# State products of linear attention in tiles of 128x32 instead of 64x64

**Profile.** One profiled execution on the slowest core, in us unless ns is written; L12 is line 12 of the kernel. 1 busy time (PEld: TensorE's weight loads), 2 busy tenths in 40 slices (PEclk: granted clock), 3 DMA queues, 4 the chain that ended last, 5 costly groups with the idle time before them and its releaser, 6 DMA issues.

```text
span 638.4 us, 16604 instructions
## 1 busy us (share of the span) xinstructions
PE 589.8 (92%) x6016; PEld 460.8 (72%) x6016; DVE 459.3 (72%) x1183; ACT 284.0 (44%) x689; POOL 225.0 (35%) x336
## 2 busy tenths in 40 slices
PE   0689899999999999999999999999999999999786
PEld 0467677777778777777777777787777778777564
DVE  2268778786868768686877869686786968667753
ACT  0563635445453534546353453645345454534011
POOL 4435352616143252604325260532526062201000
PEclk9989999999999999999999999999999999999989
DMA  5101010202010020201002020200102020000101
GB/s 157 34 1 35 2 35 2 68 2 67 2 50 16 0 66 0 66 0 58 8 4 62 0 66 0 66 0 31 34 0 66 0 66 0 34 1 1 35 2 66
DMA packets 14782, 19.16 MB, mean 30 GB/s; under 512 B 2610, under 2 KB 12707, under 8 KB 14755
## 3 DMA queue, kind: packets, MB, share of 16 engines
q1 hardware_dynamic: 11682, 10.40, 4.8%
q0 software_dynamic: 3072, 8.39, 4.7%
HBM read 10.39 MB, written 8.39 MB: 29 GB/s over the span
## 4 chain that ended last, share of the span: by engine, by line
PE 87%; DVE 6%; issue 3%; DMA 2%; ACT 2%; POOL 1%; POOLq 0%; DVEq 0%; ACTq 0%
PE front L850 14%; PE score L893 11%; PE attn L936 10%; PE score L986 8%; PE attn L947 8%; PE front L864 8%; PE cps L967 5%; PE attn L930 5%; PE front L872 5%; PE score L992 4%; PE front L835 2%; PE front L880 2%; PE attn L907 2%; DMA rows<-table_in,idx 1%; DVE state L596 1%
## 5 line engine op out<-in xcount | busy, mean ns | idle before, releaser
L578 DVE TENSOR_TENSOR probs<-score,causal 128x512 f32<-128x512 f32 x256 | 158.9, 683 | 47.6 <-PE score L893 47.5
L395 POOL TENSOR_TENSOR vz<-vraw,vscale 128x256 f32<-128x256 f32 x64 | 37.7, 622 | 123.1 <-DVE vscale L706 123.1
L936 PE MATMUL attn<-probs,vz 128*32 128x128 f32 x2048 | 70.0, 278 | 4.7 <-DVE state L596 4.7
L893 PE MATMUL score<-qeo,kT 32*128 32x256 f32 x1024 | 73.3, 400 | 0.6 <-issue 0.6
L334 POOL DMA_INDIRECT rows<-table_in,idx x64 | 62.4, 976 | 27.8 <-POOL idx L330 13.1
L365 POOL TENSOR_SCALAR xn<-rows,rstd,nmr 128x256 f32<-128x256 f32 x32 | 17.4, 552 | 149.3 <-DVE nmr L718 140.7
L947 PE MATMUL attn<-wo,attnT 128*128 128x256 f32 x256 | 65.9, 380 | 0.0
L936 PEld LDWEIGHTS attn<-probs,vz 128*32 128x32 f32 x2048 | 53.0, 110 | 16.5 <-issue 16.4
L986 PE MATMUL score<-wbase,yT 128*128 128x256 f32 x256 | 63.2, 382 | 0.0
L893 PEld LDWEIGHTS score<-qeo,kT 32*128 32x128 f32 x1024 | 46.3, 184 | 17.3 <-issue 15.9
L441 ACT ACTIVATE ksq<-front 128x256 f32<-128x256 f32 x64 | 24.6, 385 | 68.5 <-PE front L880 68.5
(11 more groups left out here) (100 smaller groups left out, 1225.3 us busy)
## 6 DMA issues: line engine op xcount, KB each, us to landing
result<-h SPq DMA_DIRECT2D x15, 512.0 KB, 2.8
rows<-table_in,idx POOLq DMA_INDIRECT x64, 2.8
result<-h SPq DMA_DIRECT2D x4, 128.0 KB, 1.8
vraw<-w_vb_in SPq DMA_DIRECT2D x1, 272.0 KB
ksq<-w_q_in SPq DMA_DIRECT2D x1, 256.0 KB, 3.4
ksq<-w_k_in SPq DMA_DIRECT2D x1, 256.0 KB, 4.2
wo<-w_o_in SPq DMA_DIRECT2D x1, 256.0 KB
wbase<-w_base_in SPq DMA_DIRECT2D x1, 256.0 KB
```

Of the source, the lines that this page charges most:

```text
L395: nc.gpsimd.tensor_tensor(v_heads(vz[a.parity], t, 0, PAIRS), v3, s3, ALU.mult) \
L578: nc.vector.tensor_tensor(probs[t % 2][:, g].rearrange("p m e l -> p (m e) l"), score[g][:].rearrange("p m e l -> p (m e) l"), causal[:].u ...
L893: mm = nc.tensor.matmul(score[g][:, m].rearrange("p e l -> p (e l)"), kT[b.parity][rows_, m, t * P:t * P + P], qeo[b.parity][rows_, m, t]. ...
L936: mm = nc.tensor.matmul(oT[GP * g:GP * g + GP, m, :], vz[b.parity][:, t, 4 * m + g, DH * odd:DH * odd + 2 * DH], probs[t % 2][:, g, m, odd ...
```

**Starting point.**

| | before |
|---|---|
| median of 3 runs | 642.25 us |
| profiled execution, its own time | 640.2 us |
| its span, first to last instruction | 638.4 us |
| TensorE matmul (PE) busy | 589.8 us, 92% |
| TensorE weight load (PEld) busy | 460.8 us, 72% |
| VectorE (DVE) busy | 459.3 us, 72% |
| ScalarE (ACT) busy | 284.0 us, 44% |
| GpSimd (POOL) busy | 225.0 us, 35% |
| granted TensorE clock | 0.995 |
| TensorE's share of the chain that ended last | 87% |

**Computes.**

```python
scores = jnp.einsum('blhd,bthd->bhlt', q, k)
scores = scores * beta.transpose(0, 2, 1)[:, :, None, :]
mask = jnp.tril(jnp.ones((L, L), dtype=scores.dtype))
scores = scores * mask
out = jnp.einsum('bhlt,bthe->blhe', scores, v).reshape(B, L, Dm)
return out @ Wo
```

**Patch.** The state matrix of each half becomes 128 wide (8 heads by 16) instead of 64 (4 heads by 16), with zeros off the heads' blocks. The masking reads each sum of 64 columns twice and multiplies it by the mask `headmask`, 128 wide. The state product of a half is then four matmuls with 128 rows contracted and 32 columns of state each, where it was two with 64 rows and 64 columns. The two additions of states work on twice the elements. `HALF` is 64, `GROUPS` is 4, `GP` is 32. `kv` and `b_kv` are as before.

```diff
-        state = sb("state", [P, T - 1, KH, HALF])
+        state = sb("state", [P, T - 1, KH, P])
...
                     nc.vector.tensor_tensor(
-                        state[:].rearrange("p t k g -> p (t k) g"), kv,
-                        quadmask[:].unsqueeze(1).broadcast_to([P, (T - 1) * KH, HALF]), ALU.mult).then_inc(kv_out, 1)
+                        state[:].rearrange("p t k (two g) -> p (t k) two g", two=2),
+                        kv.unsqueeze(2).broadcast_to([P, (T - 1) * KH, 2, HALF]),
+                        headmask[:].rearrange("p (two g) -> p two g", two=2).unsqueeze(1)
+                        .broadcast_to([P, (T - 1) * KH, 2, HALF]), ALU.mult).then_inc(kv_out, 1)
...
                         for m in range(KH):
-                            for g in range(2):
-                                rows_ = slice(HALF * g, HALF * g + HALF)
-                                nc.tensor.matmul(oT[rows_, m, :], state[rows_, t - 1, m, :],
-                                                 qT[b.parity][rows_, m, t * P:t * P + P],
+                            for g in range(GROUPS):
+                                rows_ = slice(GP * g, GP * g + GP)
+                                nc.tensor.matmul(oT[rows_, m, :], state[:, t - 1, m, rows_],
+                                                 qT[b.parity][:, m, t * P:t * P + P],
                                                  start=(m == 0), stop=False, skip_group_check=True)
```

More of the change, by code:

```diff
@@ L109, in build @@
 def build(nc, tokens, table, tok_bias, w_q, w_k, w_vb, bb, w_o, w_base, w_ar, w_b, router_b,
-          ident_in, causal_in, headmask_in, quadmask_in, halves_in, order_in, out):
+          ident_in, causal_in, headmask_in, halves_in, order_in, out):
     from contextlib import ExitStack
@@ L138, in build @@
         headmask = sb("headmask", [P, P])
-        quadmask = sb("quadmask", [P, HALF])
         halves = sb("halves", [P, 2])
@@ L291, in build @@
         loads = [(wvb_raw, w_vb.rearrange("(k p) m -> p k m", p=P)), (causal[:], causal_in),
-                 (headmask[:], headmask_in), (quadmask[:], quadmask_in), (halves[:], halves_in),
+                 (headmask[:], headmask_in), (halves[:], halves_in),
                  (bbeta[:], bb.partition_broadcast(P)),
@@ L1099 @@
         "headmask": (head[:, None] == head[None, :]).astype(np.float32),
-        "quadmask": (head[:, None] % 4 == np.arange(HALF)[None, :] // DH).astype(np.float32),
         "halves": (head[:, None] % 2 == np.arange(2)[None, :]).astype(np.float32),
```

**Estimate beforehand.** TensorE's order and waits were taken to bound the kernel: 642.25 + 6.1 (masking) - 2.5 (tiles) = 645.85 us, taken as 645.4 us since the joint between tile shapes may cost a little more than counted; range 641 to 649.

**After the run.** The edit cost 5.2% of the run time.

The changed kernel takes 675.42 us (median of 4 runs, 674.54 to 677.49), the kernel before 642.34 us: a ratio of 1.0522, 95% interval 1.0487 to 1.0557. It is 33 us slower; 645.4 us was forecast, 641 to 649.

A forecast was written before the change was run, and what follows sets the result against it.

The forecast's parts named there:

- Where the change acts the order and the waits of TensorE decide.: Opening step: TensorE is busy 92% of the span and nearly the whole chain that ended last is its own work.
- The masking of the state on VectorE, twice as wide: Masking 768 instead of 384 elements per partition takes 0.38 us more, on the path in 16 sequences: 6.1 us added.
- the two doubled additions of states: State additions double, but VectorE still waits for TensorE at the next mask, so nothing was counted.
- The tiles of 128x32 in place of 64x64: State products of chunks 1 to 3: 0.08 us saved, 48 times, 3.8 us; 2.5 us remain after one third is lost.
- The price a row: In the heads products, 32 rows take 1.01 us, 0.0316 us each; this put 16-row state products at 0.50 us.
- The saving of chunk 2: Ahead of chunk 3 TensorE stands 0.45 us for VectorE, so this saving becomes wait; one third of 3.8 us lost.
- Nothing later stands still long enough to take this back: After the masking in each sequence, no later standing absorbs its extra 0.38 us, so all 6.1 us count.
- The strongest way to the other side: Before heads products, the joint costs all 0.17 us of idle weight loads; losing it 48 times gives 8.2 us, ending at 640.2 us.

**Why the prediction was wrong.**

The main cause of the measured 33 us is none of the terms of the prediction. The change makes TensorE's program longer, by 24 matmul rows and 24 weight loads a sequence. Its loop body, two sequences long, now starts 96 instructions further on and is 96 longer, and no longer stays loaded between passes: each of the five jumps back fetches it anew (64 instruction packets of 16 KB instead of 18), TensorE stands 20.7 us in all, and with stretches at 1.2 GHz behind the stalls, and some loss around them at full clock, the five jumps come to 33.5 us. Shown from both sides: with 90 idle instructions (semaphore increments for which nobody waits) ahead of the loop the changed kernel took 640.09 us, 0.9981 of the kernel before, and with 96 such instructions the old kernel, otherwise untouched, took 672.89 us, 1.0483 of it.

Point by point:

- "Where the change acts the order and the waits of TensorE decide." Here the step failed. The order and the waits between the engines were all it counted, and the supply of TensorE's instructions, on a queue that the page before lists, was left out. The row had been there to read: 18 instruction packets in a program whose loop runs six times meant that the loop was not fetched again, so that a longer body had something to lose.
- The masking of the state on VectorE, twice as wide: forecast 0.38 us more each, 6.1 us in all, on the path. Measured 0.40 us (557 to 958 ns), and the wait for it rose from 4.7 to 11.1 us, by 6.4 us. With the wide state alone and the old tiles, the kernel took 649.25 us, 1.0133 of the kernel before (1.0083 to 1.0183), and its sequences followed each other 0.39 us later, every 37.26 us. Right, and the two doubled additions of states, counted as nothing, did cost nothing that can be seen.
- The tiles of 128x32 in place of 64x64: forecast 0.08 us saved in each state product, 2.5 us in all. Measured 0.15 us, and 0.37 us a sequence, 5.9 us in 16. This term was sized at less than half, and its gain was put in the wrong place. The state product itself takes what it took (0.57 us after, 0.58 before); the gain is the joint, the change of tile shape between it and the heads products behind it, which need 0.87 us instead of 1.01 where the shape stays. The price a row had been taken from those 1.01 us, which held the joint. With the wide state and the old tiles the heads products took 1.01 us, so the masking is not what shortened them. The Trainium skill, TensorEngine Tiling (Array Packing), Key Properties, says that changing the tiling mode drains TensorE. The 0.14 us agree with it; no run shows the drain apart from anything else at the joint.
- The saving of chunk 2 was to turn wholly into wait, since TensorE stands ahead of chunk 3 until VectorE is done: right in kind, half in size. That wait grew from 0.45 to 0.53 us, so 0.08 of the 0.15 us was lost; three joints of 0.15 us less 0.08 leave the 0.37 us a sequence.
- "Nothing later stands still long enough to take this back", said of the longer masking: true of waits between engines; the joint took back nearly all of it. Together the two terms come to 6.2 - 5.9 us, and the changed kernel with its loop moved by 90 instructions, at 0.9953 to 1.0009 of the kernel before, has the whole change at about nothing once the refetch is away. The forecast would have been high by some 3 us even then.
- The strongest way to the other side, the joint costing its full 0.17 us: nearly the joint that was measured (0.14 to 0.15). It would have given back 8.2 us; 5.9 us came, as the joint is a little smaller and a part of it is lost to the wait.

The Trainium skill, Runtime: NRT & Kernel Launch, Instruction fetch mechanics, states that TensorE's instruction memory is 128 KiB, 2048 instructions, refilled in 16 KiB blocks of 256, and that a taken branch whose target is not in the current 2-page window has to wait until the target page is fetched. Packets of 16 KB agree with the blocks, and so does this: with 218 instructions ahead of the changed kernel's loop the second stall of a jump came some 38 instructions later in the body than with none, and 218 is 38 short of 256. The window of two pages does not fit, and the measurement decides: the kernel before jumped back 1620 instructions, over six blocks, five times, and no instruction packet came between 175 and 550 us. By the page's size eight blocks are held; what the runs show is that a body which ends before the eighth block, or 8 instructions into it, stays loaded, and one that ends 78 or more into it does not. In the changed kernel some nine packets came in a pass whose body lies in eight blocks. That the loading of a further block ahead of need drives the first one out would fit this, but was only argued; what lies between 8 and 78 was not tried.

Of the clock the trace shows this: at the five jumps of the changed kernel 3.4 to 4.5 us of standing, broken by one matmul, ended at granted clock 0.50, and with the loop moved by 218 instructions 2.25 us in two pieces with 19 matmuls between did not. The Trainium skill, TensorE: Matmul & The Clock Gate, Part 1, states that the gate opens and closes by how busy TensorE has been; both stretches agree.

**What to carry to other kernels.**

When a change adds instructions inside a loop, look at the instruction queue of the page first: a packet count far below what the passes would need says that the loop stays loaded, and a change can end that. In the trace after, search for issue waits on the first instructions behind the loop's jump, equally spaced, with notches in the granted clock. To tell such a loss from the change itself, move the loop with idle instructions that hide in an initial wait, in both kernels; it takes two runs. Without them this change, worth about nothing, would have been blamed for 5%.

**What was not expected of the hardware.**

- The old kernel lost 4.8% by 96 idle instructions ahead of its loop, and with 256 the loop ran as before.
- The price of a refetch depends on where in a block the loop starts: 13.3 us for five jumps with 19 matmuls between the first stall and the second, 33.5 us with one.
- A semaphore increment on TensorE took 0.157 us in a row of 256 (40.3 us) and 0.158 us in a row of 218 (34.4 us).
